# The stage that finishes a tile also takes its root and normalises it

**Profiler page.** The page is one execution under the profiler, slowest core; times in us unless marked ns, Lnnn a source line. Parts: engine busy times, 40 slices in busy tenths (PEclk is TensorE's granted clock), DMA queues, the critical chain, the costliest instruction groups (busy, mean ns, idle before and its releaser), DMA issues. The chain is left out here.

```text
span 1778.9 us, 44433 instructions
## 1 busy us (share of the span) xinstructions
PE 1512.6 (85%) x17326; PEld 1287.1 (72%) x17326; DVE 926.1 (52%) x2126; ACT 726.8 (41%) x1698; POOL 525.9 (30%) x771
## 2 busy tenths in 40 slices
PE   6999764899997899966799969998769978888894
PEld 5888653589995678755699958997557775666794
DVE  5665557631115888737622256676465443466423
ACT  3555456524441555524133316665222232445122
POOL 3444144222212434323155413221110210433251
PEclk9999885999998999987899979999889888898897
DMA  4212002178873221012499852331100466311594
GB/s 147 55 50 51 7 8 44 54 284 330 328 278 108 56 51 50 21 32 57 157 381 353 296 208 80 94 94 50 48 4 17 153 221 214 87 39 38 210 365 172
DMA packets 107001, 235.37 MB, mean 132 GB/s; under 512 B 36584, under 2 KB 56552, under 8 KB 99664
## 3 DMA queue, kind: packets, MB, share of 16 engines
q1 hardware_dynamic: 95040, 207.41, 35.3%
q0 software_dynamic: 8016, 21.90, 3.3%
q10 hardware_dynamic: 3776, 3.67, 0.6%
HBM read 213.07 MB, written 19.79 MB: 131 GB/s over the span
## 5 line engine op out<-in xcount | busy, mean ns | idle before, releaser
L2508 ACT ACTIVATE g<-ps,b 128x128 f32<-128x128 f32 x340 | 124.8, 368 | 223.8 <-PE ps L2448 199.6
L2448 PEld LDWEIGHTS ps<-xt,w 128*128 128x128 f32 x1728 | 205.6, 192 | 9.8 <-DMA w<-in_L_ffn_w 3.2
L2448 PE MATMUL ps<-xt,w 128*128 128x128 f32 x1728 | 207.4, 275 | 4.2 <-DMA w<-in_L_ffn_w 2.1
L2459 PE MATMUL ps<-w,g 128*128 128x256 f32 x864 | 201.0, 380 | 0.8 <-DMA w<-in_L_ffn_w 0.6
L2459 PEld LDWEIGHTS ps<-w,g 128*128 128x128 f32 x864 | 157.5, 190 | 19.4 <-DMA w<-in_L_ffn_w 1.5
L2549 POOL DMA_INDIRECT results<-y,dest x85 | 83.9, 987 | 220.2 <-DVE y L2680 219.9
L2544 POOL DMA_INDIRECT x<-rows,token x82 | 80.0, 975 | 176.8 <-DVEq L2651 152.7
L2577 DVE COPY xt<-ps 128x256 f32<-128x256 f32 x85 | 36.1, 424 | 169.9 <-PE ps L2433 166.3
L2680 DVE COPY y<-ps 128x256 f32<-128x256 f32 x85 | 36.0, 424 | 157.9 <-PE ps L2459 153.4
L797 PE MATMUL ps<-c,w 128*128 128x258 f32 x512 | 94.6, 297 | 7.0 <-DVE pt L1108 5.8
L937 ACT ACTIVATE p<-sc,nmax 128x257 f32<-128x257 f32 x128 | 58.1, 503 | 81.3 <-DVE nmax L1065 81.3
(11 more groups left out here) (505 smaller groups left out, 3449.5 us busy)
## 6 DMA issues: line engine op xcount, KB each, us to landing
w<-in_L_ffn_w SPq DMA_DIRECT2D x124, 512.0 KB, 6.1
w<-in_L_ffn_w SPq DMA_DIRECT2D x46, 1024.0 KB, 4.9
c<-in_ctx SPq DMA_DIRECT2D x96, 258.0 KB, 2.9
w<-in_L_ffn_w SPq DMA_DIRECT2D x44, 256.0 KB, 3.7
rows<-in_w_L_xattn SPq DMA_DIRECT2D x32, 192.0 KB, 2.5
rows<-in_w_L_xattn SPq DMA_DIRECT2D x8, 768.0 KB
values<-v SPq DMA_DIRECT2D x8, 544.0 KB, 3.0
vx<-values SPq DMA_DIRECT2D x32, 136.0 KB, 3.4
```

The lines of the kernel that those rows point to most:

```text
L2448: mm = nc.tensor.matmul(hidden_bank(par, h), b.w1[:, at, c, h * P:(h + 1) * P], b.xt[:, par, c, :], start=c == 0, stop=c == DC - 1)
L2459: mm = nc.tensor.matmul(k.ps[:, YB + par, 0:D], b.g[:, par, h, :], b.w2[:, at, h, :], start=h == 0, stop=h == HC - 1)
L2508: nc.scalar.activation(b.g[:, par, h, :], hidden_bank(par, h), func, bias=b.b1[:, at, h:h + 1]).then_inc(s.g_ready, 1)
```

**Old kernel.**

- time, median of 3 runs: 1767.51 us (1760.91 to 1773.04)
- span of the profiled execution: 1778.9 us
- TensorE (PE) busy: 1512.6 us, 85%
- VectorE (DVE) busy: 926.1 us, 52%
- ScalarE (ACT) busy: 726.8 us, 41%
- GpSimd (POOL) busy: 525.9 us, 30%
- normalisations, line 627: 112, median 406 to 407 ns
- idle time of PE ahead of the turns (line 441) put down to line 627, tile `z_sb`: 59.1 us in 10 waits

**Task.**

```python
def _layernorm(x, axis=-1, eps=1e-05):
    m = jnp.mean(x, axis=axis, keepdims=True)
    v = jnp.var(x, axis=axis, keepdims=True)
    return (x - m) / jnp.sqrt(v + eps)

x = x + _L0_xattn_ref(_layernorm(x, axis=-1), ctx_768, ctx_768, ...)
x = x + _L0_attn_ref(_layernorm(x, axis=-1), ...)
x = x + _L0_ffn_ref(_layernorm(x, axis=-1), ...)
...
x = x + _L3_xattn_ref(_layernorm(x, axis=-1), ctx_768, ...)
x = x + _L3_attn_ref(_layernorm(x, axis=-1), ...)
x = x + _L3_ffn_ref(_layernorm(x, axis=-1), ...)
```

**Change tried.**

`prepare` no longer takes roots or normalises: it starts with the turns of both halves. Every stage that finishes tiles of x now runs `root_of` on ScalarE, `invert` on VectorE and `norm_of` on VectorE or, for early tiles, on GpSimd, for groups of tiles. L1_attn (`after == "added"`), L3_gqa (`after == "turned"`) and the last mixture (`finish`) also take their own closing roots and scalings in smaller groups, some of them before the last tile's product. In `prepare` VectorE rounds the first weight instead of ScalarE.

```diff
+def root_of(k, first, stop, eps=0, scale=1.0):
+    return k.nc.scalar.activation(k.std[:, first:stop], k.mv[:, first:stop, 1], ACT.Sqrt, bias=k.eps[:, eps:eps + 1], scale=scale)
+def invert(k, first, stop):
+    return k.nc.vector.reciprocal(k.rstd[:, first:stop], k.std[:, first:stop])
+def norm_of(k, engine, src, t, dst=None):
+    dst = k.z if dst is None else dst
+    return engine.tensor_scalar(dst[:, t, :], src[:, t, :], k.mv[:, t, 0:1], k.rstd[:, t:t + 1], ALU.subtract, ALU.mult)
...
 def load_inputs(k):
+            for pair in range(NT // 2):
+                act.wait_ge(s.settled, 2 * pair + 2)
+                root_of(k, 2 * pair, 2 * pair + 2).then_inc(s.rooted, 1)
...
+            def normalise(pair):
+                dve.wait_ge(s.rooted, pair + 1)
+                invert(k, 2 * pair, 2 * pair + 2).then_inc(s.inverted, 1)
+                dve.wait_ge(s.inverted, pair + 1)
+                for t in range(2 * pair, 2 * pair + 2):
+                    norm_of(k, nc.vector, k.x, t)
...
 def prepare(...)
                 for t in range(HT):
-                    pe.wait_ge(s.norm_done, half * HT + t + 1)
...
-            if known:
-                deviation(0)
...
-            norm(0)
-            if known:
-                norm(1)
...
             if ws:
+                nc.vector.tensor_copy(r.w[:, HI, :, starts[0]:starts[1]], ws[0]).then_inc(s.first_hi, 1)
                 split(0)
...
 def cross_attention(...)
+            nc.scalar.activation(k.warm[:], k.eps[:, 0:1], ACT.Sqrt)
+            act.wait_ge(s.settled, NT - 2)
+            root_of(k, 0, NT - 2).then_inc(s.rooted, 1)
+            act.wait_ge(s.settled, NT - 1)
+            root_of(k, NT - 2, NT - 1).then_inc(s.rooted, 1)
             take_turned_outputs(NT - 1)
-            nc.scalar.activation(k.warm[:], k.eps[:, 0:1], ACT.Sqrt)
+            act.wait_ge(s.settled, NT)
+            root_of(k, NT - 1, NT).then_inc(s.rooted, 1)
...
 def absorbed_attention(...)
             take_turned(B - 1, 1, BT - 1)
-            nc.scalar.activation(k.warm[:], k.eps[:, 0:1], ACT.Sqrt)
+            for first, stop in ((0, NT - 2), (NT - 2, NT - 1), (NT - 1, NT)):
+                act.wait_ge(s.settled, stop)
+                root_of(k, first, stop, eps=2, scale=1.0 + LN_EPS).then_inc(s.rooted, 1)
...
+            for group in range(3, NT - 2):
+                pool.wait_ge(s.inverted, 1)
+                norm_of(k, nc.gpsimd, k.x, group)
...
             note(NT - 2)
-            for group in range(NT - 1):
-                settle(group)
+            settle(NT - 2)
+            deviate(0, NT - 2, 1)
+            for group in range(3):
+                norm_of(k, nc.vector, k.x, group)
+            deviate(NT - 2, NT - 1, 2)
+            norm_of(k, nc.vector, k.x, NT - 2)
             take_outputs(NT - 1)
             add(NT - 1)
             note(NT - 1)
             settle(NT - 1)
+            deviate(NT - 1, NT, 3)
+            norm_of(k, nc.vector, k.x, NT - 1)
...
 def self_attention(...)
+            if after is None:
+                pool.wait_ge(s.inverted, 1)
+                for i in range(NT - 3):
+                    norm_of(k, nc.gpsimd, into, i)
...
+                if after == "added" and i == NT - 1:
+                    invert_own(0, 4, 1)
+                    add_scaled(0)
+                    add_scaled(1)
+                    note_sum(0)
+                    note_sum(1)
...
+            if after == "added":
+                note(NT - 2)
+                add_scaled(2)
+                add_scaled(3)
+                add(NT - 1)
...
 def mixture(...)
+                    if pair:
+                        deviate(pair - 2)
+                elif pair:
+                    complete(pair - 2)
```

More of the change, by code:

```diff
@@ L486, in _ @@
             turn(0)
-            if known:
-                turn(1)
+            turn(1)
             if units:
                 product(0, 0)
-            if not known:
-                turn(1)
             for n in range(1, len(units)):
@@ L585, in _ @@
                 take_product(0, 0)
-            if not (known and units):
+            if not units:
                 take_turned(1)
@@ L612, in _ @@
         def _(dve):
[L613 to L628, removed]
             def split(half):
@@ L699, in _, with transpose_channels @@
                 take_turned(1)
-def transpose_channels(k, src, dst, adds):
+            if once:
+                deviation_after()
+def transpose_channels(k, src, dst, adds, normed):
     nc = k.nc
-    with stage(k, "turned added noted") as (block, s):
+    with stage(k, "turned added noted settled rooted inverted") as (block, s):
         @block.tensor
@@ L716, in _, with settle, deviate @@
         def _(act):
-            nc.scalar.activation(k.warm[:], k.eps[:, 0:1], ACT.Sqrt)
+            for q in range(NT // 2):
+                act.wait_ge(s.settled, 2 * q + 2)
+                root_of(k, 2 * q, 2 * q + 2).then_inc(s.rooted, 1)
+        @block.gpsimd
+        def _(pool):
+            for t in range(NT - 3):
+                pool.wait_ge(s.inverted, t // 2 + 1)
+                norm_of(k, nc.gpsimd, dst, t, normed)
         @block.vector
         def _(dve):
+            def settle(q):
+                for t in range(2 * q, 2 * q + 2):
+                    dve.wait_ge(s.noted, t + 1)
+                    nc.vector.bn_aggr(k.mv[:, t, :], k.stats[:, t, :]).then_inc(s.settled, 1)
+            def deviate(q):
+                dve.wait_ge(s.rooted, q + 1)
+                invert(k, 2 * q, 2 * q + 2).then_inc(s.inverted, 1)
             def note(q):
@@ L731, in _ @@
                     note(q - 1)
+                    settle(q - 1)
+                if q > 1:
+                    deviate(q - 2)
             note(NT // 2 - 1)
-            for t in range(NT):
-                dve.wait_ge(s.noted, t + 1)
-                nc.vector.bn_aggr(k.mv[:, t, :], k.stats[:, t, :])
+            deviate(NT // 2 - 2)
+            settle(NT // 2 - 1)
+            dve.wait_ge(s.inverted, NT // 2 - 1)
+            norm_of(k, nc.vector, dst, NT - 3, normed)
+            deviate(NT // 2 - 1)
+            dve.wait_ge(s.inverted, NT // 2)
+            for t in range(NT - 2, NT):
+                norm_of(k, nc.vector, dst, t, normed)
 def cross_attention(k, w, qt, given, clamp=None):
@@ L1462, in body @@
                             note(group - 2)
+                        if last and gpar == 0 and j > 0:
+                            for g in range(2 * j - 2, min(2 * j, NT - 3)):
+                                settle(g)
+                        if end and j == 1:
+                            settle(NT - 3)
                         if not begin:
@@ L1617, in _ @@
             if after == "turned":
+                pe.wait_ge(s.shifted, NT)
                 for half in range(2):
@@ L1633, in spread_keys, with root_own @@
                     nc.scalar.mul(out, keys, k.quarter4[:, e:e + 1]).then_inc(s.spread_act, 1)
+            def root_own(first, stop):
+                act.wait_ge(s.noted if after == "turned" else s.settled, stop)
+                nc.scalar.activation(b.root[:, first:stop], k.mv[:, first:stop, 1], ACT.Sqrt,
+                                     bias=k.eps[:, 1:2] if after == "turned" else k.eps[:, 0:1]).then_inc(s.rooted, 1)
             def probs(i):
@@ L1687, in _ @@
                                             ALU.add).then_inc(s.y_biased, tiles.stop - tiles.start)
+            if after is None:
+                pool.wait_ge(s.inverted, 1)
+                for i in range(NT - 3):
+                    norm_of(k, nc.gpsimd, into, i)
+            if after == "added":
+                pool.wait_ge(s.x_inverted, 1)
+                for i in range(4):
+                    norm_of(k, nc.gpsimd, k.x, i)
+                pool.wait_ge(s.x_inverted, 2)
+                norm_of(k, nc.gpsimd, k.x, 4)
         @block.vector
@@ L1765, in _ @@
                     note(i - 2)
-            note(NT - 2)
-            add(NT - 1)
-            note(NT - 1)
-            if after is not None:
-                dve.wait_ge(s.rooted, 1)
-                nc.vector.reciprocal(b.inverse[:], b.root[:]).then_inc(s.inverted, 1)
-                dve.wait_ge(s.inverted, 1)
-            if after == "added":
-                for i in range(NT):
-                    dve.wait_ge(s.scaled, i + 1)
-                    nc.vector.scalar_tensor_tensor(k.x[:, i, :], into[:, i, :], b.inverse[:, i:i + 1], k.x[:, i, :],
-                                                   ALU.mult, ALU.add).then_inc(s.x_added, 1)
-                    if i:
-                        note_sum(i - 1)
-                note_sum(NT - 1)
-                for i in range(NT):
-                    dve.wait_ge(s.noted, NT + i + 1)
-                    nc.vector.bn_aggr(k.mv[:, i, :], k.stats[:, i, :])
@@ new lines, in _ @@
+            if after is None:
+                deviate(0, NT - 3, s.rooted, s.inverted, 1)
+                note(NT - 2)
```

(160 more changed lines are left out.)

357 lines of the change are left out of this document (142 added, 215 removed).

**Outcome.** New time over old: 1.0231, so slower.

The change made the kernel slower: 1808.74 us, median of 4 runs (1806.14 to 1815.14), against 1766.84 us (1760.91 to 1773.04) for the kernel before on the same chip; ratio 1.0231, 95% interval 1.0195 to 1.0266. That is 42 us.

A forecast was written before the change was run, and what follows sets the result against it. After the first tile TensorE's turns, not the normalisations, set the pace. Losses (cross attentions 5, start 2.5, GpSimd and doubled waits 2) against gains of about 7 plus small change, on 1767.5, gave 1767 us, range 1750 to 1780.

The forecast's parts named there:

- the price of GpSimd's tiles: Stage tails: at 0.97 us an operation, five may outlast VectorE by about 1 us in some; 2 us with doubled waits.
- The boundaries gain next to nothing: Stage boundaries: the last tile's aggregate, root, reciprocal, normalisation and switch stay in series, about 1.3 us again; other seven already hidden.
- The strongest way to the other side: All fourteen prepare stages: if shortened heads let products start about 1.5 us earlier, the time would be near 1745 us.
- The loading stage: First load: loses up to 2.67 us, since all eight normalisations now precede the switch; booked as 2.5.
- Three cross attentions, 1.7 us late each: L2_xattn: VectorE's copy of the last outputs starts 1.7 us late; same expected of L0_xattn and L1_xattn; 5 us together.
- L1_attn gains 3 us: L1_attn: half its closing scalings and statistics done before the last product, about eight operations of 0.4 us, gain 3 us.
- L3_gqa and the very end: L3_gqa gains 1.5 us; at the very end scaling runs between the arriving rows, not after them, gaining 2 to 3.
- The sum of the rest: Whole kernel: losses and gains together come to 1 to 3 us slower to slightly faster, on 1767.5 us.

**Why the prediction was wrong.**

**The main cause, stated outright.** The change put 60 normalisations on GpSimd at the ends of stages, ahead of the barrier that every engine must reach. With GpSimd's normalisations and their waits left out, so that 60 tiles stayed unnormalised, the kernel took 1779.4 us, 0.5% over the kernel before, where with them it took 1808.7 us, 2.3% over it. So 29 us of the 42 (32 us by the two ratios) are GpSimd's. The trace says the same: in ten stages TensorE's first turn of the next stage comes later than VectorE's last instruction would allow, by 32 us in sum, and with GpSimd's part left out it comes late in none of them. Some 10 us of the 32 are GpSimd's drains in two stages, the other 22 us its tiles.

**The step that failed: the price of GpSimd's tiles.** The prediction allowed about 1 us "in some tails" (ends of stages), and in its sum 2 us for GpSimd and doubled waits together, from another GpSimd operation on about a tile that took 0.97 us. The runs put the term at about 30 us. Two things were wrong with it.

- The count and the unit. A tile costs GpSimd 1.22 us (median), and up to 1.98 us beside some of VectorE's work, where VectorE needs 0.33 us. In an attention tail five of them in a row start only when VectorE has inverted the roots of the first five tiles. In L0_attn VectorE still had 3.5 us to do from there on (342.2 to 345.7 us). Five tiles at 0.97 us would be 4.9 us, 1.4 us too long, which is near the prediction's 1 us; GpSimd took 6.27 us, and the turns came 2.8 us late. And the wait came in ten stages, not in some: even 1 us in each is 10 us, where the sum had 2. With 51 of the tiles on VectorE, all work kept, the kernel took 1792.1 us: 17 us back (13 us by the ratios).
- The drain. At a stage's end, ahead of its signal to the barrier, GpSimd runs a drain, and after a stage with indirect DMAs that takes 3.75 us (L0_ffn) and 6.35 us (L1_ffn) beyond its last instruction, in the kernel before as after. Before, it lay behind the wait for returning rows. The normalisations, which wait for VectorE, moved it behind themselves and so into the open. With a drain added ahead of them the two stages became 3.7 and 6.4 us shorter, and the kernel took 1800.2 us. The prediction did not mention the drain at all.

**The boundaries gain next to nothing: half right.** The prediction held that root, reciprocal and one normalisation of the last tile stay in series, and that the other seven normalisations had been hidden behind the turns. Of a stage boundary as a whole that held: the prepare stages became 20 to 22 us shorter in sum, about 1.5 us for each of fourteen, and eleven of the stages whose ends now hold roots and normalisations (the loading stage and the ten with late turns) are, even with GpSimd's part left out, 15 to 28 us longer than in the two traces of before. The time moved over the barrier. What the prediction missed is that hidden work costs its length once it stands ahead of the barrier; it charged that to the loading stage, and to the others no more than GpSimd's 2 us. With 51 of GpSimd's tiles done by VectorE these eleven stages took 761.8 us, against 748.2 us with all 60 left undone: 14 us more. The strongest way to the other side, heads (starts of the prepare stages) 1.5 us shorter at 1745 us, had the heads right and forgot that the tails would take it back.

**The loading stage: right, and under-sized.** The prediction was a loss of up to 2.67 us, booked as 2.5. The stage took 9.0 and 9.7 us in the two traces of before and 15.15 us after. The roots wait for the constants, which land at 9.38 us, 1.4 us after the last tiles of x, and VectorE, held by the first pair's normalisation, takes the statistics of the last four tiles only after that. In the trace after, first normalisation, then statistics that could have been taken earlier:

```profile
9.40 0.20 ACT L343 ACTIVATE warm_sb<-consts_sb 128x1 f32<-128x1 f32 x1 [7.40 <-DMA consts_sb<-in_const]
...
9.82 0.17 DVE L317 RECIPROCAL rstd_sb<-std_sb 128x2 f32<-128x2 f32 x1 [3.39 <-ACT std_sb L312]
10.03 0.73 DVE L323 TENSOR_SCALAR z_sb<-x_sb,mv_sb,rstd_sb 128x256 f32<-128x256 f32 x2
10.68 0.75 DVE L360 BATCH_NORM_STATS2 stats_sb<-x_sb 128x6 f32<-128x256 f32 x2
```

Leaving the roots and normalisations of this stage out as well took the time from 1779.4 to 1774.3 us, medians of ten runs each: about 5 us.

**Three cross attentions, 1.7 us late each: one of three.** The prediction held that in L0_xattn, L1_xattn and L2_xattn the normalisations of early tiles delay the last outputs. In L2_xattn VectorE did make TensorE wait, 2.24 us for the last outputs against 0.79 us before, so 1.45 us longer:

```profile
1254.56 0.41 DVE L323 TENSOR_SCALAR z_sb<-x_sb,mv_sb,rstd_sb 128x256 f32<-128x256 f32 x1
1254.89 0.68 DVE L1462 COPY vo<-ps 128x512 f32<-128x512 f32 x1
1255.62 1.99 PE L1277 MATMUL ps<-store_sb,vo 128*128 128x256 f32 x8 [2.24 <-DVE vo L1462]
```

In L0_xattn and L1_xattn VectorE finished these normalisations and then still waited 2.9 and 5.1 us for TensorE's last weighted sum, so nothing was lost there (L0_xattn 193.3 us, 193.9 to 194.2 before). The step was carried over from one tail to two others without a look at which engine came last in them.

**L1_attn gains 3 us: wrong in sign.** The prediction held that scalings and statistics done before the last product shorten this stage. The scalings and statistics of the first half do run earlier, but VectorE is the engine that ends this tail. Its instructions ahead of the last tile's addition put that addition off from 32.3 us after the start of the stage to 36.5, and the normalisations came on top: the stage took 40.4 and 40.6 us before, 46.34 after, 42.84 with GpSimd's tiles left out. Work moved earlier on the engine that ends this stage was not moved off the path.

**L3_gqa and the very end: near.** The L3_gqa stage gained 0.5 to 0.7 us of 1.5 predicted (38.17 us after, 38.71 and 38.91 before), and the prepare stage ahead of it another 1.0. The last stage, predicted 2 to 3 us shorter, took 137.0 us in the trace after and 138.7 to 140.5 in five other runs that share its code, against 140.2 and 140.8: between nothing and 3.8 us.

**The sum of the rest: in the forecast, in part by luck.** With GpSimd's part and the loading stage's left out the kernel stands at 1.0017 of the kernel before (0.9991 to 1.0043), which agrees with the forecast of "1 to 3 us slower to slightly faster". But that kernel leaves 68 of the 112 normalisations undone, and its terms missed in both directions: L1_attn lost 2 us instead of gaining 3, and two of three cross attentions lost nothing instead of 1.7 us each. The bulk of the 42 us are the two terms that the prediction priced too low, GpSimd's (about 30 us against 2) and the loading stage's (about 5 us against 2.5).

**What to carry to other kernels.**

A barrier ends with the slowest engine, so work given to an idle engine at the end of a stage is priced as a chain of its own: start of its first input, count times its own unit, plus what that engine has to do at the barrier; here five tiles in 6.3 us against 3.5 us that VectorE had left. Work that was hidden behind the next stage's first instructions gained nothing here by being done ahead of the barrier, and cost what was not hidden there. The engine that ended the tail of L1_attn gained nothing by doing its part in another order. Where GpSimd had issued indirect DMAs, an early drain, while it would have waited anyway, kept the drain's price off the end: 3.7 and 6.4 us in the two stages.

**What the runs showed of the hardware that was not expected.**

- **GpSimd's drain took longer the more indirect DMAs the stage had issued.** It took 3.75 us after 45 of them in the trace (22 gathers and 23 scatters, L0_ffn and the last stage alike) and 6.35 us after 77 (38 and 39, L1_ffn), 0.083 us each both times, and 0.05 to 0.08 us in stages without any. It is paid once: after an added drain the closing one ended 0.06 us after the last normalisation. Nor is it a wait for the last rows to land: with the normalisations left out and the waits kept, the closing drains started 15 and 19 us after the last scatter of their stage and still took 3.74 and 6.35 us.
- **A normalisation of 128 x 256 f32 elements takes GpSimd 1.22 us (median) and VectorE 0.33 us from one to the next**, a ratio of 3.7. The Trainium skill, page "GPSIMD Engine Reference", section "4.1 Engine selection", puts elementwise operations with one input on GpSimd at roughly line rate; for this size the measurement decides otherwise.
- **GpSimd's normalisation is stretched beside some of VectorE's instructions.** Timeline after, in the tail of L1_ffn:

```profile
1051.41 0.85 DVE L2759 SCALAR_TENSOR_TENSOR x_sb<-back,share,ps 128x256 f32<-128x256 f32 x2
...
1051.61 9.00 POOL L323 TENSOR_SCALAR z_sb<-x_sb,mv_sb,rstd_sb 128x256 f32<-128x256 f32 x6 [12.06 <-DVE rstd_sb L317]
1052.18 1.67 DVE L2759 SCALAR_TENSOR_TENSOR x_sb<-back,share,x_sb 128x256 f32<-128x256 f32 x4
```

Of the six normalisations the two that started while VectorE summed two tiles of SBUF (`back` and `x_sb`) lasted 1.96 and 1.98 us, the other four 1.22 to 1.25. The Trainium skill, page "SBUF — State Buffer", section "Who interferes with whom", says that a VectorE instruction with two SBUF inputs contends with a GpSimd instruction that reads SBUF; the trace agrees for these two, by 0.75 us each. Two of the other four had started some 0.6 us ahead of such sums and ran on beside them, and kept 1.22 us. VectorE's four sums took 1.67 us in both kernels.
